# A cross-attention and FFN kernel on one core: weights loaded once, the last FFN in three rounds, another cyclic order of all engines

## The chip, the cores and the metric

One core of one Trainium2 chip runs the whole kernel. The metric is the device time of one execution in microseconds, the median of several runs.

## The reference

The input x and the context ctx are 64 batches of 64 x 256 (channels x positions), all f32. Everything outside this is left out here:

```python
xn  = layernorm(x)                                   # over the 256 positions
q   = einsum('oc,bcn->bon', Wq, xn)                  # 8 heads of 64
k,v = split(einsum('oc,bcm->bom', Wkv, ctx))
sim = einsum('bhdi,bhdj->bhij', q, k); attn = softmax(sim)
x   = x + einsum('oc,bcn->bon', Wout, attn @ v) + bout
n   = layernorm(x)                                   # 64*64 rows of 256
g, u = (n @ gate_w.T) * gate_s, (n @ up_w.T) * up_s  # 704 wide
out = x + ((silu(g) * u) @ down_w.T) * down_s
```

There is no scale in the softmax, and the FFN's weights are ternary with a scale for each row.

## The kernel before, in words

Two batches make a pair (a and b), 128 rows; there are 32 pairs, 0 to 31. Products are made in fp16 with the operand split in a rounded part (hi) and the rest (lo), so that most products have three passes. The attention's weights are folded once at the start: set_a (TensorE, line 687) makes Wk^T Wq for each head and split_a rounds it; set_t and wout_t transpose Wout; set_b (line 699) makes Wv^T Wout^T and split_b rounds it. weight_products (line 664) makes both. ffn:0 to ffn:5 transpose the FFN's weights, after ScalarE has scaled them (scale_gu, scale_d, line 908).

The items of one pair, with the engine and line that each shows in the profile:

- SP moves data: load_x (606), load_c (610), load_pair (614, x again for the residual), move (625 and 626, the rounded x and ctx from `stage` into `xc`), move_hi and move_lo (k's two parts into `km`), store (618). At the start SP also loads Wq (load_q, 646) and the up weights (592 to 596). ScalarE's queue loads Wkv and Wout (load_kvo, 888 to 893), the gate weights and the down weights.
- LayerNorm of x: stats, mean, eps, nmr on VectorE (1113 to 1125), rstd and the rests x_lo and c_lo on GpSimd (1291, 1279, 1286), xn, x_hi and c_hi on ScalarE.
- Keys: k (TensorE, 779 and 773; 8 matmuls), k_hi (ScalarE, a copy helper at 878), k_lo (VectorE, 1102). The row maxima: mx in four items per pair (733), each on two duos, max (VectorE, 1079), mt (transposes, 814) and max_row (ScalarE). `ones:0` to `ones:3` fill the rows of `km` that carry the maxima into the scores; two are ScalarE's, two VectorE's.
- Scores s:0 to s:3 per batch (721, 722; 8 matmuls), exp (ScalarE, 948), p_hi (ScalarE), p_lo (GpSimd, 1256). Values g (796, 802), g_hi, g_lo. av (756 to 758; 48 matmuls in 16 groups of three), rsum and norm (VectorE, 1089, 1096), sum (GpSimd, 1271), yt (transposes, 823), x2 (VectorE, 1135, residual).
- FFN: LayerNorm, xt (831), xt_hi, xt_lo (1155), gu (844: gu:0 has 48 matmuls, gu:1 18), tanh (1012), gate (1161), up (1170 to 1175), h_hi (ScalarE), h_lo (1184 to 1188), down (859, 17 matmuls), finish (VectorE, 1196), store. Two more rounds, 2 and 3, are the halves of round 0 with 24 matmuls each; the kernel before has their code and doesn't use it.

PSUM is four duos of two banks. The suffix of a TensorE item names its place: `/w3` is duo 3, `/w32` duos 3 and 2, `/f3` and `/h3` are duo 3 (and the order of the passes), `/n5` bank 5. Before an item TensorE waits for whoever reads what its banks held last (bank_free).

Every engine works through an order written out by hand: PE_BEFORE and so on up to the loop, then PE_ORDER and so on as the loop's body, then PE_AFTER. `@4` behind an item of the body is its lag: how many batches' or pairs' periods it lies behind the newest. The loop makes two periods in one turn, 20 in all; the orders before and behind it repeat nearly the same cycle for the rest of the 32 pairs. Each engine runs its queue in order, so an item that waits holds all behind it.

Of the kernel before, what the change touches and what calls it, by code (L numbers as in the profile page):

```python
# [74 lines left out]
SP_ORDER = orders("""
    move_hi:b@3 load_x@0 move_lo:a@3 load_pair@5 move_lo:b@3 store@7 load_c@1 move@2 move_hi:a@2
# [5 lines left out]
    s:1a.0/w1 s:1b.0/w3 s:0b.0/w0 mx:0a.1/w12 s:0a.0/w3 mx:0b.1/w20 g:b.1/h3 s:2b.0/w1 ffn:4.0/n0 mt:b.1/n1
    mx:1a.1/w12 av:1a.0/w3 ffn:1.0/w1 av:0b.0/w2 mt:a.1/n6 k:b.2/h0 s:3a.1/w3 s:2a.1/w1 mx:1b.2/w23 k:a.2/h0
    av:0a.0/w1 g:a.1/f2 s:1a.1/w3 s:3b.1/w1 s:1b.1/w0 mx:0a.2/w32 s:0b.1/w1 av:1b.0/w0 mx:0b.2/w23 g:b.2/h1
    s:0a.1/w0 s:2b.1/w2 ffn:5.0/n1 mt:b.2/n0 mx:1a.2/w23 ffn:2.0/w1 av:1a.1/w3 yt.0/n0 av:0b.1/w2 mt:a.2/n7
    k:b.3/f0 s:3a.2/w3 s:2a.2/w1 mx:1b.3/w23 k:a.3/h0 av:0a.1/w1 g:a.2/f2 s:1a.2/w3 s:1b.2/w0 s:3b.2/w1
# [1243 lines left out]
```

## Time and profile before

| | us |
|---|---|
| median of 3 runs | 875.01 (874.97 to 876.03) |
| the profiled execution | 874.44 |
| its span in the trace | 872.5 |
| TensorE busy in the span | 825.8 |
| ScalarE, GpSimd, VectorE busy | 764.8, 756.1, 749.8 |

The profile is of one execution. PE is TensorE's matmuls, PEld its weight loads, DVE VectorE, ACT ScalarE, POOL GpSimd, SPq and ACTq the DMA issues of SP and ScalarE. Loads and matmuls overlap, so that the sum of two groups can exceed the span. In a line of a timeline the bracket names the idle time of that engine just before, and who ended it; "issue" stands where no releaser is seen.

### The profile page before, as it was taken

What the parts mean: (1) busy time and instruction counts of PE and PEld (TensorE: products, weight loads), DVE (VectorE), ACT (ScalarE), POOL (GpSimd) and SP (SyncE); (2) the same over time, 40 slices, a digit from 0 to 9 for tenths busy, and PEclk for the clock granted to TensorE, in tenths of its full rate; (3) what the DMA queues carried; (4) which work ended last, traced back from release to release, by engine and by line L of the source; (5) the groups of instructions that cost most, each with busy time, mean ns of one, the idle gap of its engine ahead of it and who ended that gap; (6) DMA issues with size and microseconds to landing.
All of it is one profiled execution on the core that took longest, in us unless ns stands there. A gap on an engine that the chain in (4) does not pass through costs nothing.

```text
span 872.5 us, 32545 instructions
## 1 busy us (share of the span) xinstructions
PE 825.8 (95%) x12490; PEld 647.0 (74%) x12490; DVE 749.8 (86%) x1271; ACT 764.8 (88%) x1053; POOL 756.1 (87%) x577
## 2 busy tenths in 40 slices
...
GB/s 199 109 116 110 105 101 89 105 92 67 107 116 96 105 82 87 92 114 114 85 108 83 76 104 114 109 90 99 87 74 113 114 101 97 97 77 101 69 8 19
DMA packets 68142, 83.62 MB, mean 96 GB/s; under 512 B 13104, under 2 KB 39088, under 8 KB 68080
## 3 DMA queue, kind: packets, MB, share of 16 engines
...
q8 instruction: 44, 0.72, 0.4%
q14 instruction: 18, 0.15, 0.1%
...
## 4 chain that ended last, share of the span: by engine, by line
PE 54%; DVE 19%; issue 8%; POOL 8%; ACT 7%; DMA 3%; SPq 2%; DVEq 0%; ACTq 0%; POOLq 0%
PE duo L721 10%; PE duo L722 9%; DVE nmax L1079 7%; PE duo L859 6%; POOL p_lo L1256 5%; PE duo L733 5%; PE duo L756 4%; PE duo L758 3%; PE duo L757 3%; PE duo L844 3%; PE duo L802 3%; ACT p_f L948 3%; PE duo L779 2%; PE duo L796 2%; DVE late L1161 2%
## 5 line engine op out<-in xcount | busy, mean ns | idle before, releaser
L1256 POOL TENSOR_TENSOR p_lo<-p_f,p_hi 128x1024 f16<-128x1024 f32 x250 | 531.3, 2142 | 9.7 <-ACT p_hi L878 9.2
L1079 DVE TENSOR_REDUCE nmax<-duo 128x4 f16<-128x1024 f32 x256 | 308.0, 1220 | 52.0 <-PE duo L733 50.9
L948 ACT ACTIVATE p_f<-duo 128x1024 f32<-128x1024 f32 x256 | 252.5, 1032 | 26.2 <-PE duo L722 15.7
L878 ACT ACTIVATE p_hi<-p_f 128x1024 f16<-128x1024 f32 x256 | 265.0, 1062 | 0.4
L721 PE MATMUL duo<-xc,km 128*128 128x256 f16 x1024 | 237.2, 274 | 7.7 <-DMA km<-kk_hi 1.5
L722 PE MATMUL duo<-xc,km 72*128 72x256 f16 x1024 | 236.7, 273 | 0.0
L756 PE MATMUL duo<-g_hi,p_hi 128*128 128x65 f16 x2048 | 198.0, 194 | 1.5 <-DVE heads L1096 0.8
L757 PE MATMUL duo<-g_lo,p_hi 128*128 128x64 f16 x2048 | 197.9, 192 | 0.0
L758 PE MATMUL duo<-g_hi,p_lo 128*128 128x65 f16 x2048 | 197.8, 193 | 0.0
L756 PEld LDWEIGHTS duo<-g_hi,p_hi 128*128 128x128 f16 x2048 | 186.5, 97 | 5.0 <-DVE nmax L1079 1.1
L757 PEld LDWEIGHTS duo<-g_lo,p_hi 128*128 128x128 f16 x2048 | 186.1, 98 | 0.8
L758 PEld LDWEIGHTS duo<-g_hi,p_lo 128*128 128x128 f16 x2048 | 186.1, 97 | 0.0
L1271 POOL TENSOR_TENSOR heads<-heads 128x512 f32<-128x512 f32 x126 | 126.9, 1007 | 35.1 <-DVE heads L1096 32.2
L721 PEld LDWEIGHTS duo<-xc,km 128*128 128x128 f16 x1024 | 100.2, 98 | 51.4 <-ACT p_f L948 13.8
L844 PE MATMUL duo<-xt_hi,gu_hi 128*128 128x128 f16 x704 | 121.3, 219 | 1.2 <-DVE xt_lo L1155 1.0
L844 PE MATMUL duo<-xt_lo,gu_hi 128*128 128x128 f16 x704 | 121.0, 219 | 0.0
L844 PE MATMUL duo<-xt_hi,gu_lo 128*128 128x128 f16 x704 | 121.0, 219 | 0.0
L722 PEld LDWEIGHTS duo<-xc,km 72*128 72x128 f16 x1024 | 100.2, 98 | 15.3
L1096 DVE TENSOR_TENSOR heads<-duo,rsum 128x512 f32<-128x512 f32 x128 | 87.9, 688 | 5.8
L733 PE MATMUL duo<-kk_hi,xc 64*128 64x512 f16 x512 | 79.1, 388 | 10.4 <-ACT p_f L948 4.9
L1102 DVE TENSOR_TENSOR kk_lo<-duo,kk_hi 128x1024 f16<-128x1024 f32 x64 | 78.0, 1218 | 5.4 <-ACT kk_hi L878 3.6
L844 PEld LDWEIGHTS duo<-xt_hi,gu_hi 128*128 128x128 f16 x704 | 68.8, 98 | 13.6 <-issue 6.2
...
## 6 DMA issues: line engine op xcount, KB each, us to landing
km<-kk_hi SPq DMA_DIRECT2D x128, 256.0 KB, 3.9
km<-kk_lo SPq DMA_DIRECT2D x128, 128.0 KB, 2.4
xc<-stage SPq DMA_DIRECT2D x64, 128.0 KB, 2.4
c_in<-in_ctx_dram SPq DMA_DIRECT2D x32, 128.0 KB, 2.1
x_pair<-in_x_dram SPq DMA_DIRECT2D x32, 128.0 KB, 2.2
x_in<-in_x_dram SPq DMA_DIRECT2D x32, 128.0 KB, 2.1
...
out_dram<-late SPq DMA_DIRECT2D x32, 128.0 KB, 1.7
```

Source lines behind the costliest of these rows:

```text
L721: mm(o, km[:, slot, h % 2, 0, at:at + P], xc[:, slot, 1, :], start=True, stop=False)
L722: last = mm(o, km[0:D + H, slot, h % 2, 1, at:at + P], xc[0:D + H, slot, 0, :], start=False, stop=True)
L733: last = mm(duo[int(where[1 + odd])][:, hp * 512:(hp + 1) * 512], xc[part, slot, 1, it * P:(it + 1) * P], kk_hi[part, slot, 2 * hp:2 * hp ...
L756: mm(o, ph, gh, start=jt == 0, stop=False)
L757: mm(o[:, 0:D], ph, gl, start=False, stop=False)
L758: last = mm(o, pl, gh, start=False, stop=jt == IT - 1)
L844: last = mm(o, a[:, j, w, :], b[:, j, :], start=n == 0, stop=n == len(passes) - 1)
L878: return nc.scalar.activation(o, i, ACT.Copy)
L948: nc.scalar.activation(p_f[:, e.off % 2, u].rearrange("p h n -> p (h n)"), in_bank("s", e, u), ACT.Exp).then_inc(done["exp"], 1)
L1079: V.tensor_reduce(nmax[:, e.off % 2, it, 4 * odd:4 * odd + 4], in_bank("mx", e, it, odd).rearrange("p (h n) -> p h n", n=N), AX_X, ALU.max ...
L1256: G.tensor_tensor(row(p_lo[:, e.off % 2, u]), row(p_f[:, e.off % 2, u]), row(p_hi[:, e.off % 2, u]), ALU.subtract).then_inc(done["p_lo"], 1)
L1271: G.tensor_tensor(o, a, b, ALU.add).then_inc(done["sum"], 1)
```

## The change

The diff has three parts. The weights Wk and Wv, which were loaded twice each, side by side, are loaded once, and weight_products writes its two copies by two matmuls. For the last pair the FFN's round 0 is made as rounds 2 and 3, and down as 12 and 5 matmuls. All five engines get another body of the loop and other orders before and behind it; the items of a period are the same.

```diff
-        wk2, wv2 = raw(H // 2, 2, D), raw(H // 2, 2, D)
+        wk_sb, wv_sb = raw(H // 2, D), raw(H // 2, D)
...
                 for hp in range(H // 2):
-                    for odd in range(2):
-                        half, dst = slice(odd * D, (odd + 1) * D), tile_at(where)[:, odd * 512 + hp * D:odd * 512 + (hp + 1) * D]
-                        last = mm(dst, own[half, hp].rearrange("p a c -> p (a c)"), other[half, hp, :], start=True, stop=True)
+                    for copy_of in range(2):
+                        for odd in range(2):
+                            half, at = slice(odd * D, (odd + 1) * D), odd * 512 + hp * D
+                            last = mm(tile_at(where)[copy_of * D:(copy_of + 1) * D, at:at + D], own[half, hp, :],
+                                      other[half, hp, :], start=True, stop=True)
...
+KEEP = {}
+            def keep_busy(count_of, dst):
+                for _ in range(count_of):
+                    mm(dst[:, 0:512].rearrange("p (r n) -> p r n", n=P), ident16[:],
+                       ident16[:].unsqueeze(1).to_broadcast([P, 4, P]), start=True, stop=True)
...
                 bank_free(pe, e, at)
+                if isinstance(e.g, int):
+                    keep_busy(KEEP.get((item[0], item[1], item[2], item[3]), 0), tile_at(item[4]))
...
-                pe.wait_ge(ld_a, 3 * 16)
-                weight_products(wk2, wq_sb, where).then_inc(set_done["set_a"], 1)
+                pe.wait_ge(ld_a, 2 * 16)
+                weight_products(wk_sb, wq_sb, where).then_inc(set_done["set_a"], 1)
...
             def load_kvo(e, k):
-                for c in range(2):
-                    act.dma_start(wk2[:, :, c, :], kv[0]).then_inc(ld_a, 16)
+                act.dma_start(wk_sb, kv[0]).then_inc(ld_a, 16)
                 act.dma_start(wout_sb[0:D, :], wout).then_inc(ld_o, 16)
-                for c in range(2):
-                    act.dma_start(wv2[:, :, c, :], kv[1]).then_inc(ld_b, 16)
+                act.dma_start(wv_sb, kv[1]).then_inc(ld_b, 16)
...
             def silu_gate(pr, r):
                 dve.wait_ge(done["tanh"], count("tanh", pr, r))
+                if isinstance(pr.g, int) and 2 * pr.g + pr.off == NPAIR - 1:
+                    dve.wait_ge(done["up"], count("up", pr.back(1), 0 if r in WIDE else r))
```

The body of the loop (GpSimd's left out), and the pieces before and behind it of which the prediction speaks:

```diff
 PE_ORDER = orders("""
-    gu:0@6/w1 av:1a@4/w3 mt:b@3/n1 yt@5/n0 av:0b@4/w2 mt:a@3/n6 k:b@2/f0 s:3a@3/w3 s:2a@3/w1 mx:1b@2/w32 k:a@2/h0
-    av:0a@4/w1 g:a@3/h2 s:1a@3/w3 s:3b@3/w1 s:1b@3/w0 mx:0a@2/w32 s:0b@3/w1 av:1b@4/w0 g:b@2/f1 mx:0b@2/w23
-    xt@5/n0 down@6/n1 s:0a@3/w2 s:2b@3/w1 gu:1@5/n0 mx:1a@2/w23
+    s:1b@4/w2 av:1b@5/w1 mx:0a@3/w23 g:b@3/h0 s:0a@4/w1 xt@6/n4 down@7/n5 mx:0b@3/w31 s:2b@4/w2 gu:1@6/n0 yt@5/n1
+    mx:1a@3/w32 gu:0@6/w1 mt:b@3/n1 av:0b@4/w2 mt:a@3/n1 av:1a@4/w3 k:b@2/f0 s:1a@3/w2 s:3a@3/w1 s:2a@3/w3
+    mx:1b@2/w02 g:a@3/h1 av:0a@4/w3 s:3b@3/w2 s:0b@3/w0 k:a@2/f3
 ACT_ORDER = orders("""
-    g_hi:a@4 exp:1a@4 exp:3b@4 exp:1b@4 c_hi@2 xn@2 exp:0b@4 xn2@6 p_hi:1b@4 g_hi:b@3 xt_hi@6 p_hi:0b@4 x_hi@2
-    exp:0a@4 exp:2b@4 tanh:1@6 p_hi:1a@4 p_hi:2b@4 p_hi:0a@4 h_hi:1@6 tanh:0@6 p_hi:3b@4 max_row:b@3 max_row:a@3
-    h_hi:0@6 k_hi:b@2 exp:3a@3 exp:2a@3 p_hi:3a@3 k_hi:a@2 p_hi:2a@3
+    h_hi:1@6 max_row:b@3 tanh:0@6 p_hi:3b@4 max_row:a@3 xn@1 h_hi:0@6 k_hi:b@2 exp:1a@3 exp:3a@3 exp:2a@3
+    p_hi:3a@3 g_hi:a@3 p_hi:2a@3 exp:3b@3 x_hi@1 k_hi:a@2 exp:1b@3 exp:0b@3 xn2@5 p_hi:1b@3 g_hi:b@2 c_hi@0
+    xt_hi@5 exp:0a@3 p_hi:0b@3 p_hi:1a@3 exp:2b@3 tanh:1@5 p_hi:0a@3 p_hi:2b@3
 DVE_ORDER = orders("""
-    max:0b@3 g_lo:b@3 xt_lo@6 eps@1 max:1b@3 stats@0 finish@7 gate:1@6 max:3a@3 up:1@6 max:2a@3 h_lo:1@6 gate:0@6
-    rsum:1a@4 norm:1a@4 x2@5 up:0@6 rsum:0b@4 stats2@5 norm:0b@4 h_lo:0@6 k_lo:b@2 nmr@1 mean2@5 max:3b@2 max:2b@2
-    rsum:0a@4 eps2@5 norm:0a@4 k_lo:a@2 g_lo:a@3 max:1a@2 nmr2@5 max:0a@2 rsum:1b@4 norm:1b@4 mean@0
+    nmr2@6 norm:1b@5 max:0a@3 max:1a@3 g_lo:b@3 xt_lo@6 finish@7 max:0b@3 max:1b@3 gate:1@6 x2@5 up:1@6 max:3a@3
+    h_lo:1@6 stats2@5 max:2a@3 gate:0@6 nmr@1 rsum:0b@4 up:0@6 norm:0b@4 mean2@5 rsum:1a@4 eps2@5 h_lo:0@6
+    norm:1a@4 stats@0 k_lo:b@2 max:3b@2 mean@0 max:2b@2 rsum:0a@4 norm:0a@4 g_lo:a@3 k_lo:a@2 rsum:1b@4 eps@0
 SP_ORDER = orders("""
-    move_hi:b@3 load_x@0 move_lo:a@3 load_pair@5 move_lo:b@3 store@7 load_c@1 move@2 move_hi:a@2
+    load_x@0 move_lo:a@3 move_lo:b@3 load_c@0 move_hi:b@2 load_pair@4 store@6 move_hi:a@2 move@1
 PE_BEFORE = script("""
-    set_t.0/n3 set_a.0/w2 set_b.0/w3 k:b.0/f2 k:a.0/f1 mx:1b.0/w30 mx:0b.0/w02 mx:0a.0/w13 mt:b.0/n5 ffn:3.0/n0
+    set_t.0/n3 set_a.0/w2 set_b.0/w2 k:b.0/f3 k:a.0/h1 mx:1b.0/w20 mx:0a.0/w32 mx:0b.0/w10 mx:1a.0/w32 g:b.0/h0
 ACT_BEFORE = script("""
-    load_kvo.0 ones:0.0 c_hi.0 xn.0 x_hi.0 wout_t.0 load_gate.0 xn.1 load_down.0 k_hi:b.0 c_hi.1 xn.2 x_hi.1
-    k_hi:a.0 scale_gu.0 scale_d.0 max_row:b.0 ffn_hi:3.0 ones:1.0 g_hi:b.0 c_hi.2 ffn_hi:0.0 max_row:a.0 k_hi:b.1
+    ones:0.0 load_kvo.0 xn.0 c_hi.0 x_hi.0 c_hi.1 wout_t.0 load_gate.0 xn.1 ones:1.0 k_hi:b.0 k_hi:a.0 c_hi.2
+    x_hi.1 scale_gu.0 load_down.0 g_hi:b.0 c_hi.3 ffn_hi:0.0 max_row:a.0 k_hi:b.1 ffn_hi:3.0 max_row:b.0 exp:3a.0
...
 SP_BEFORE = script("""
+    load_x.0 load_c.0 load_q.0 load_x.1 load_c.1 load_x.2 move.0 load_c.2 load_up.0 load_c.3 move.1 move_hi:b.0
...
 PE_AFTER = script("""
-    av:1a.31/w0 av:0b.31/w2 av:1b.31/w1 xt.30/n1 down.29/n6 yt.31/n0 gu:1.30/n4 gu:0.30/w0 xt.31/n7 gu:0.31/w3
-    gu:1.31/n5 down.30/n2 down.31/n6
+    xt.31/n0 gu:2.31/n6 gu:3.31/n7 gu:1.31/n4 down.30/n5 down.31/n1 down:1.31/c1
 DVE_AFTER = script("""
-    nmr2.31 xt_lo.31 gate:1.30 gate:0.30 up:1.30 up:0.30 h_lo:1.30 h_lo:0.30 gate:0.31 up:0.31 gate:1.31 up:1.31
-    finish.30 h_lo:0.31 h_lo:1.31 finish.31
+    h_lo:0.30 finish.30 gate:2.31 up:2.31 gate:3.31 up:3.31 h_lo:2.31 gate:1.31 up:1.31 h_lo:3.31 h_lo:1.31
+    finish.31
```

Before, SP's order at the start was load_c.0 load_pair.0 load_x.0 load_q.0 load_x.1 load_up.0 load_c.1 load_x.2 move.0. VectorE's order before the loop began with ones, stats.0 stats.1 mean.0 mean.1 eps.0 nmr.0, and begins now with ones, stats.0 mean.0 eps.0 stats.1 nmr.0.

## Rows read from the trace of the kernel before

**Rows 1.** Page, part 1: busy us (share of the span) and instructions

```profile
PE 825.8 (95%) x12490; PEld 647.0 (74%) x12490; DVE 749.8 (86%) x1271; ACT 764.8 (88%) x1053; POOL 756.1 (87%) x577
```

**Rows 2.** Windows: length, busy PE, PEld, DVE, ACT, POOL, clock, DMA, GB/s

```profile
0.00:24.00 24.00, 9.04 (x70) 5.92 (x70) 8.62 (x23) 8.25 (x13) 6.90 (x17) 1.00 0.69 181
46.00:102.00 56.00, 49.88 (x693) 34.88 (x692) 47.74 (x70) 54.16 (x69) 51.60 (x38) 1.00 0.50 121
...
102.00:257.00 155.00, 151.33 (x2321) 118.49 (x2318) 134.69 (x227) 139.02 (x189) 142.57 (x107) 1.00 0.37 94
257.00:769.00 512.00, 504.11 (x7740) 398.59 (x7738) 453.08 (x780) 466.32 (x642) 476.43 (x361) 1.00 0.38 97
...
865.20:872.50 7.30, 2.69 (x17) 1.86 (x17) 2.16 (x6) 0.92 (x3) 0.00 (x0) 0.72 0.10 36
```

**Rows 3.** One line's instructions: x2, window 487 to 650

```profile
L1135 DVE SCALAR_TENSOR_TENSOR x<-duo,bout_col,x_pair x7: 475/475/476, 492.6 to 646.2; 128x256 f32<-128x256 f32 x7
```

**Rows 4.** Timeline, window 493 to 497.5: start, us, engine, line, operation [idle, releaser]

```profile
493.28 0.60 PE L779 MATMUL duo<-xc,a_hi 128*128 128x256 f16 x4
494.14 0.28 PE L721 MATMUL duo<-xc,km 128*128 128x256 f16 x1
...
494.37 1.02 ACT L878 ACTIVATE kk_hi<-duo 128x1024 f16<-128x1024 f32 x1
...
495.28 2.20 ACT L948 ACTIVATE p_f<-duo 128x1024 f32<-128x1024 f32 x2
495.34 0.10 PEld L721 LDWEIGHTS duo<-xc,km 128*128 128x128 f16 x1 [0.42 <-DVE late L1184]
...
495.42 1.23 DVE L1102 TENSOR_TENSOR kk_lo<-duo,kk_hi 128x1024 f16<-128x1024 f32 x1
...
496.63 0.12 PEld L733 LDWEIGHTS duo<-kk_hi,xc 64*128 64x128 f16 x4 [0.50 <-issue]
```

**Rows 5.** One line's instructions: first matmul line of attend, window 497.84 to 499.40

```profile
L756 PE MATMUL duo<-g_hi,p_hi x16: 192/193/198, 497.8 to 499.2; 128*128 128x65 f16 x16
```

**Rows 6.** Chain of waits, window 0 to 30: start, us, what

```profile
2.61 5.66 DMA x_in<-in_x_dram
...
11.99 0.50 SPq L625
...
13.90 5.72 DMA xc<-stage
```

**Rows 7.** Timeline of the start, window 0 to 24

```profile
4.88 2.00 ACT L878 ACTIVATE km<-ident 8x1024 f16<-8x1024 f32 x2
...
7.85 1.97 PE L669 MATMUL duo<-p_f 64*128 64x64 f32 x16
...
10.64 0.69 DVE L1055 TENSOR_TENSOR a_lo<-duo,a_hi 128x512 f16<-128x512 f32 x1
...
19.75 1.01 PE L779 MATMUL duo<-xc,a_hi 128*128 128x256 f16 x4 [6.42 <-DMA xc<-stage]
```

**Rows 8.** Page, part 6: DMA issues, KB each, us to landing

```profile
xc<-stage SPq DMA_DIRECT2D x64, 128.0 KB, 2.4
```

**Rows 9.** Chain of waits, window 855 to 872.5

```profile
859.45 3.85 PE duo L844 x66
863.29 1.87 PE duo L859 x17
...
866.78 0.29 DVE late L1188
...
867.21 2.70 PE duo L859 x17
```

**Rows 10.** Timeline of VectorE, window 862 to 870

```profile
862.96 0.69 DVE L1161 SCALAR_TENSOR_TENSOR late<-late,duo 128x512 f32<-128x512 f32 x1
...
864.28 0.41 DVE L1161 SCALAR_TENSOR_TENSOR late<-late,duo 128x256 f32<-128x256 f32 x1
...
865.37 0.42 DVE L1196 SCALAR_TENSOR_TENSOR late<-duo,x 128x256 f32<-128x256 f32 x1
```

More of the change, by code:

```diff
@@ L82 @@
[L82 to L86, printed above, removed]
@@ L129 @@
+    g_hi:a.8 exp:3b.8 k_hi:a.9 exp:1b.8 exp:0b.8 p_hi:1b.8 xn2.6 g_hi:b.9 xt_hi.6 c_hi.11 exp:0a.8 p_hi:0b.8
+    p_hi:0a.8 exp:2b.8 tanh:1.6 p_hi:1a.8 p_hi:2b.8
 """)
 DVE_BEFORE = script("""
-    ones:2.0 stats.0 stats.1 mean.0 mean.1 eps.0 nmr.0 eps.1 split_a.0 nmr.1 stats.2 mean.2 eps.2 nmr.2 stats.3
-    mean.3 split_b.0 eps.3 k_lo:b.0 max:3b.0 max:2b.0 k_lo:a.0 max:0b.0 max:1b.0 max:0a.0 max:1a.0 stats.4 nmr.3
-    ffn_lo:3.0 mean.4 eps.4 max:2a.0 max:3a.0 g_lo:b.0 ffn_lo:0.0 k_lo:b.1 ones:3.0 max:3b.1 k_lo:a.1 max:2b.1
@@ L139 @@
-    rsum:1b.1 norm:1b.1 max:0b.3 max:1b.3 g_lo:b.3 xt_lo.0 mean.7 x2.1 stats2.1 gate:1.0 max:2a.3 up:1.0 max:3a.3
-    h_lo:1.0 gate:0.0 rsum:1a.2 norm:1a.2 up:0.0 mean2.1 rsum:0b.2 eps.7 norm:0b.2 h_lo:0.0 k_lo:b.4 eps2.1
-    stats.8 max:3b.4 max:2b.4 rsum:0a.2 nmr.7 norm:0a.2 k_lo:a.4 g_lo:a.3 max:0a.4 max:1a.4 nmr2.1 rsum:1b.2
-    mean.8 norm:1b.2 max:0b.4 max:1b.4 g_lo:b.4 finish.0 xt_lo.1 eps.8 max:2a.4 gate:1.1 max:3a.4 up:1.1 x2.2
-    gate:0.1 up:0.1 rsum:1a.3 h_lo:1.1 norm:1a.3 rsum:0b.3 norm:0b.3 h_lo:0.1 stats2.2 k_lo:b.5 mean2.2 eps2.2
```

260 lines of the change are left out of this document (136 added, 124 removed).

## The prediction

> **What bounds the kernel now.** The busy line of the page [rows 1] comes first: TensorE 825.8 of 872.5 us, GpSimd, ScalarE and VectorE 86 to 88% each. No engine is idle enough to be forgotten, and TensorE is the one with the least left. The windows [rows 2] split this: in the 512 us of the loop TensorE is busy 504.11 us (98.5%), in the first 24 us only 9.04; from 46 to 102 us the bound is ScalarE, 54.16 of 56 us; in the last 7.3 us nothing is busy and the granted clock is 0.72. So three places can give time: the start, about 25 periods of one repeated order, and the end. The period is read from the residual sum x2, once per period: seven of them from 492.6 to 646.2 us [rows 3], so 153.6/6 = 25.6 us. Where TensorE stops inside a period shows in the timeline of one [rows 4]: the weight load of s:2a starts at 495.34 after 0.42 idle, released by h_lo (VectorE, late), and that of mx:1b at 496.63 after 0.50, which is 0.32 after the exponential that cleared its banks (495.28 + 1.03). The other engines' idle time costs nothing by itself; it is the slack that the new order spends.
>
> The profiled execution took 874.44 us, 0.57 below the median 875.01. I sum against 874.44 and add 0.57 at the end.
>
> **The loop.** The items of a period are the same in both orders on every engine, so TensorE's work, about 24 us, stays, and the changes between 64-row and 128-row matmuls are eight in both. What changes is who waits. Gone: the wait of s:2a for h_lo:0, which now has s:1a and s:3a ahead of it, and the wait of mx:1b for exp:3a, whose banks it no longer takes: 0.42 + 0.50 = 0.92 us a period [rows 4].
>
> New, each worked out from [rows 4] and [rows 5]:
> - A: k:a now stands last and takes duo 3, and mx:0a two items later takes duo 3 again, so it waits for k_hi:a and k_lo:a. Chain: k starts at 493.28 and k_hi at 494.37, at most 1.09 (0.97 if ScalarE is free); 1.02 for k_hi, 0.03 over to VectorE, 1.23 for k_lo, 0.05 to 0.32 back: 3.30 to 3.69. Cover: k 0.86 (493.28 to 494.14), s:1b 0.90 (495.34 to 496.13 and one more pitch), av:1b 16 groups of three from 497.8 to 499.2, 1.44 with the last group's pitch, and 0.1 for the change of rows: 3.30. A costs 0 to 0.39; I take 0.19, since neither queue has much ahead of these two.
> - B: mx:1a takes duos 3 and 2, s:2b wrote duo 2 with gu:1 and yt between. Chain: 1.10 to the exponential, 1.03, and the same 0.32 as above: 2.45. Cover 0.90 + 1.0 (18 matmuls at 3.85/66 [rows 9]) + 0.2 for two transposes and 0.1 for the change of rows (both estimates, from the 0.86 of k and its eight pitches) = 2.2. B costs 0.23, between 0 and 0.3.
> - C: mx:0b takes duos 3 and 1, s:0a wrote duo 1 with xt and down between. The cover (2.9) is longer than B's, but exp:0a stands behind three other ScalarE items: 0 to 0.24, I take 0.24.
> - Small: xt and max:0a for a bank, av:0a with exp:2a, mx:1b with k_lo:b: 0.2 together, between 0 and 0.35.
> Together 0.86 come and 0.92 go: a period of 25.55, for which I write 25.6, no change. The bounds are 0.3 less (all new waits near their lower ends) and 0.3 more. Times 25 periods: 0, from -7.5 to +7.5.
>
> ScalarE, VectorE and GpSimd keep their sums, and the c, x and xn roundings are made a period earlier (lags one less), so the moves of x and ctx have more time to land. SP passes load_pair and store behind move_hi:b, both with a period to spare. In 102 to 257 us TensorE idles 3.67 us [rows 2]; at the loop's share it would be 155 x 7.89/512 = 2.39. The excess is 1.3, and the earlier moves can save some of it: -0.7, from -1.3 to +1. The drain has the same items in nearly the same density: 0, plus or minus 1.5.
>
> **The start.** The chain of work [rows 6] goes through two transfers: x_in of the second pair, issued at 2.61, 5.66 us long, and the last move of x and ctx into xc, issued at 13.90, 5.72 long; k:b.0 starts at 19.75 [rows 7]. The edits: two 128 KB loads of ScalarE's queue go; x.0 is SP's first issue (0.74 instead of 1.66), and eps.0 and the normalisation stand ahead of the second pair's statistics. Now the other way: before, from landing (2.61 + 5.66 = 8.27) to the first move's issue at 11.99 [rows 6] were 3.7 us. After, x.0 lands between 0.74 + 0.4 + 2.4 = 3.5 (the unhurried 128 KB move of [rows 8]) and 0.74 + 5.66 = 6.4; but ScalarE fills its ones until 6.88 [rows 7] and only then makes xn, and xn, x_hi and x_lo follow one another at some 0.6 each, so the first move is issued between 8.9 and 10.1. Its four parts take 1.9 to the last issue, and landing 2.4 to 5.72: k:b.0 between 13.4 and 17.9. TensorE must have made set_a, its split and set_b by then. set_a takes 1.97 [rows 7]; set_b has moved from its own duo into set_a's and so stands behind split_a on VectorE, which ended 1.5 after set_a (11.33 against 9.82). With Wq landing at 7.8 as before: 7.85 + 1.97 + 1.5 + 1.97 = 13.3. That is just ahead of the move's landing, which covers it, so it costs nothing; with the earliest landing it would be the later of the two by nothing to speak of. But both products are now 16 matmuls each on 64x64 tiles instead of 8 on 64x128 (the row counts 16 for the 8 of before, two passes for each matmul of 4-byte values). Where two run at a time as in the row, each product takes 3.94, and k:b.0 starts at 17.3 at the earliest, 1.4 later than I take it: the sum would be 873.9. The Trainium skill, TensorEngine Tiling (Array Packing), section Tiling Modes, has it that 64x64 gives four independent tiles, which can load and multiply in parallel; by it each product would stay at 1.97 and the sum at 872.5; no row here shows four at a time. From the window 13.4 to 17.9 I take 15.9 for k:b.0, 3.9 less than 19.75.
> Does it last? ScalarE bounds 46 to 102 us, and its items there are the same. Ahead of it one filling of ones (2.00 us, as the first in [rows 7]) leaves the dense stretch behind scale_d and now stands ahead of k_hi:b.0, in the first 24 us where ScalarE is busy for 8.25 [rows 2]; up to 2 us of the gain rest on that alone. scale_d stands later, with the same work. I take -4.0, from -1 to -6.4.
>
> **The end.** Before, the chain [rows 9] is gate_up of pair 31 at 859.45 (66 matmuls, 3.85), down.30 (17, 1.87), then ScalarE and VectorE on h, then down.31 at 867.21, 2.70 long since the granted clock fell: 0.72 is the mean of the last stretch [rows 2], between the levels of 2.4 and 1.2 GHz, after TensorE had idled 2.1 us. The three rounds have the same 66 matmuls, and down.30 still ends at 865.16. What VectorE did meanwhile is in [rows 10]: gate:0.31 at 862.96, gate:1.31 at 864.28, and only then finish.30 at 865.37. After, finish.30 stands ahead of gate:2.31. It waits for down.30, and eleven VectorE operations (gates, ups, h_lo) queue behind it: from 865.7 the six halves at 0.42 each (a gate of 256 columns took 0.41), gate and up of round 1 at 1.05 (864.28 to 865.37), and its h_lo, the last in line, at 0.57 (two pieces, of which the chain shows one at 0.29): 4.1 in all, so h_lo:3 ends at 869.2 and h_lo:1 at 869.8. TensorE idles from 865.16 on, 4 us where it was 2.1, and down.31 can begin its 12 matmuls only at 869.3. At full pace (1.87/17 = 0.11 each) it ends at 871.1 (12 done at 870.6, then the 5), at twice that 873.1, against 869.91: +1.2 to +3.2. I take +2.2. The extra wait on up of pair 30 is met long before. keep_busy has an empty table and issues nothing.
>
> **Sum.** -4.0 (start) -0.7 (entry) + 0 (loop) + 0 (drain) + 2.2 (end) = -2.5: 871.9, and with 0.57 **872.5 us**.
>
> **Rivals.**
> 1. The loop's new waits stay near their lower ends, 0.3 off a period: 874.4 - 2.5 - 7.5 + 0.6 = 865. For it: A and B are differences of a few tenths between long sums, and both covers are TensorE work that cannot shrink. Against: GpSimd has 476.43 of 512 us [rows 2] and leaves 1.8 a period, so a p_lo that comes late eats it.
> 2. The other side: A, B and C at their upper ends, +0.25 a period (0.39 + 0.3 + 0.24 + 0.24 = 1.17 against 0.92): 872.5 + 6.2 = 878.7. It decides at mx:0a: as soon as k_lo:a on VectorE begins over 0.2 late, behind norm:0a or g_lo:a, the period passes 25.8, and each 0.1 there costs 2.5 us. For it: k_lo:a has two items in front of it on VectorE, and whatever TensorE has left in the period queues behind the blocked maxima. Against: those two items are short, 0.9 together.
> 3. The start's gain doesn't reach the end (ScalarE or the landing of the weights holds 46 to 102 us, or the products take twice as long): start -1, so 874.4 - 1 - 0.7 + 2.2 + 0.6 = 875.5, no change. That is also what an order which does less than it says would give.
>
> **Chances.** Forecast 0.40, rival 1 0.15, rival 2 0.25, rival 3 0.20. A measurement of this kernel can tell 0.2% (1.75 us) from no change. The forecast's own spread (870 to 875) lies mostly in faster: 0.31 of its 0.40, 0.08 in same; rival 1 is faster; rival 2 slower but for a small part; rival 3 is same in 0.12, slower in 0.06. Faster 0.47, same 0.23, slower 0.30. The range goes to rival 1's figure and past rival 2's: 865 to 880; the likeliest case alone 870 to 875.
>
> **What would show it.** Start: k:b.0 near 15.9 and x_in.0 landed by 6.4. Loop: seven x2 in the middle 25.6 apart; idle ahead of s:2a gone, new idle ahead of mx:0a and mx:1a of 0.2 each. End: finish.30 at the end of down.30 with gate:2.31 right after it, TensorE idle for 4 us, a granted clock under 0.72 in the last stretch. A period of 25.3 or 25.9, or a k:b.0 after 18 us, proves me wrong.

## The result, and the profile after

The changed kernel takes **891.84 us** (median of 4 runs, 890.42 to 898.08); the kernel before took 875.52 beside it. The ratio is 1.0195, with an interval of 1.017 to 1.022: slower by 16 us, where 872.5 was forecast, and outside the range. The profiled execution took 892.05 us.

The busy line of the page, which answers to [rows 1]; the line numbers of the changed kernel are some 12 to 14 higher:

```profile
PE 833.1 (94%) x12522; PEld 641.5 (72%) x12522; DVE 752.9 (85%) x1274; ACT 771.3 (87%) x1055; POOL 756.5 (85%) x577
```

The windows of the changed kernel, columns as in [rows 2]:

```profile
0.00:24.00 24.00, 9.40 (x110) 4.57 (x110) 14.69 (x26) 15.19 (x29) 7.24 (x17) 1.00 0.66 175
24.00:46.00 22.00, 16.58 (x120) 9.92 (x122) 14.19 (x16) 12.91 (x17) 4.19 (x3) 0.92 0.60 129
...
102.00:257.00 155.00, 148.94 (x2275) 114.83 (x2273) 130.79 (x223) 136.20 (x183) 137.58 (x101) 0.99 0.38 95
257.00:769.00 512.00, 503.87 (x7678) 392.58 (x7676) 450.40 (x775) 467.33 (x637) 473.75 (x359) 1.00 0.39 98
```

The second window of the kernel before was

```profile
24.00:46.00 22.00, 16.68 (x123) 9.66 (x124) 20.66 (x23) 21.71 (x37) 4.04 (x6) 1.00 0.43 108
```

In the first 24 us ScalarE works for 15.19 us where it had 8.25: the early start is there. It is gone by 46 us, when ScalarE has 28.1 us behind it against 30.0, and in two of the windows shown the granted clock is under 1.00, where the trace before has 1.00 in all of them. The window from 257 to 769 hides its loss: 503.87 us busy against 504.11, but with 62 matmuls fewer in it.

The start of the residual sum x2 marks the stretches better than fixed times, since there is one x2 for each pair in both. Its row in the middle of the loop, against [rows 3]:

```profile
L1147 DVE SCALAR_TENSOR_TENSOR x<-duo,bout_col,x_pair x7: 476/477/479, 496.3 to 651.0; 128x256 f32<-128x256 f32 x7
```

154.7/6 = 25.78 us a period, 25.6 before. With the same marks in all 32 pairs, and TensorE's idle time counted as the time from one item's start to the next's, less the shortest that such an item takes in the traces (a slow clock counts as idle so), the difference of 17.8 us between the spans (872.5 and 890.3) falls into four:

```
TensorE's idle time, us          before   changed   difference
start to x2.9                     55.7      63.6       +7.9
x2.9 to x2.25 (16 periods)        28.3      30.9       +2.6
x2.25 to x2.31 (drain)            10.4      14.7       +4.3
behind x2.31 (the end)             4.2       7.2       +3.0
```

How the loss is shared out depends on this count. The marks themselves lie at 313.4, 723.2 and 854.7 us before and at 316.0, 728.4 and 869.4 now: by them alone the four stretches are 2.6, 2.6, 9.5 and 3.1 us longer. The new order has made 4002 matmuls by x2.9 where the old one had made 4102; this work, some 5 us, is made up in the drain and counts as no one's loss above. The start's figure is also good to about 2 us only: x2.9 starts at 316.0, 317.9, 314.5 and 317.1 us in the traces of the changed kernel, e3, e6 and e10 (below), which differ in nothing ahead of it.

**The start.** TensorE's first items, in the timeline of 6 to 15 us:

```profile
6.78 1.13 PE L674 MATMUL duo<-p_f 64*64 64x64 f32 x32
12.41 1.13 PE L674 MATMUL duo<-p_f 64*64 64x64 f32 x32 [4.50 <-DVE a_lo L1067]
14.45 0.80 PE L791 MATMUL duo<-xc,a_hi 128*128 128x256 f16 x3 [0.91 <-DMA xc<-stage]
```

Each product takes 1.13 us for 32 passes where it took 1.97 for 16 [rows 7]; k:b.0 starts at 14.45 instead of 19.75, 5.3 us sooner. (The granted clock reads 1.00 here in both traces, but the pace is slow: the first four matmuls of k:b.0 take 1.01 us before [rows 7], and four like them 0.60 in the loop [rows 4].) The loss comes afterwards, and two places of it stand out. One is in the chain of waits at 100 to 113 us:

```profile
100.35 0.64 POOL stage L1293
101.05 0.47 SPq L628
...
105.27 1.48 SPq L609
106.79 0.59 SPq L636
107.43 5.30 DMA km<-kk_hi
...
112.86 0.27 PE duo L733
```

SP's queue stands at move.4 (L628) until GpSimd has made x_lo.4 at 101.0. Four issues of it, two of move_hi:b.3, and one of load_x.8 (L609, 1.48 us; the xn.6 that it needs had ended at 103.7) come before move_hi:a.3 at 106.79, whose transfer takes 5.3 us. ScalarE had k_hi:a.3 ready at 94.4. TensorE waits for km from 109.7 to 112.86 with s:3a.3. And behind the wait the clock falls, in the windows:

```profile
102.00:114.00 12.00, 8.86 (x183) 8.08 (x181) 9.77 (x22) 8.15 (x15) 11.83 (x7) 1.00 0.71 167
114.00:118.00 4.00, 4.00 (x23) 1.98 (x21) 1.27 (x5) 3.02 (x3) 1.72 (x3) 0.57 0.02 4
```

Four microseconds at 0.57, near the lower level of 1.2 GHz, with 23 matmuls. The other place is of the same kind, s:3a.0 at 35 us, in the timeline and the windows:

```profile
35.27 0.27 PE L733 MATMUL duo<-xc,km 128*128 128x256 f16 x1 [3.84 <-DMA km<-kk_lo]
```
```profile
36.00:38.00 2.00, 2.00 (x12) 1.43 (x11) 0.66 (x3) 1.02 (x1) 0.00 (x0) 0.51 0.42 106
```

From 38 to 40 us the granted clock is 0.64, then 1.00.

**The loop.** Waits of TensorE's weight loads in two neighbouring periods, in the timeline:

```profile
488.91 0.10 PEld L808 LDWEIGHTS duo<-b_lo,xc 64*128 64x128 f16 x2 [0.61 <-ACT p_f L960]
...
492.90 0.14 PEld L745 LDWEIGHTS duo<-kk_hi,xc 64*128 64x128 f16 x4 [0.38 <-issue]
...
495.80 0.14 PEld L745 LDWEIGHTS duo<-kk_hi,xc 64*128 64x128 f16 x4 [0.27 <-issue]
...
513.86 0.14 PEld L745 LDWEIGHTS duo<-kk_hi,xc 64*128 64x128 f16 x4 [0.21 <-issue]
...
516.35 0.20 PEld L843 LDWEIGHTS duo<-ident,xn 128*128 128x128 f32 x2 [0.42 <-issue]
```

They are g:b, mx:0b and mx:1a of one period, then mx:0a and xt of the next. The brackets are idle time of the loads, not what the item loses. Counted as above, from start to start less the shortest, and as the mean of the periods between x2.11 and x2.25, the items that change are:

```
us a period      before   changed
s:2a              0.29     0.00
mx:1b             0.45     0.10
mx:0b (C)         0.01     0.31
mx:1a (B)         0.10     0.24
mx:0a (A)         0.10     0.20    0.29 and 0.11 in turn
g:b               0.12     0.17    0.04 and 0.30 in turn
xt                0.10     0.16    0.32 and 0.00 in turn
all items         1.81     1.97
```

Of each mx row of the changed kernel some 0.10 is the change from 128-row to 64-row matmuls, which is no wait (mx:0a and mx:1a before had only that), and so is the 0.10 of xt and most of the 0.12 of g:b before. What is waiting is then 0.64 before (s:2a 0.29, mx:1b 0.35) and 0.78 now (C 0.21, B 0.14, A 0.10, g:b 0.17, xt 0.16). That is 0.14 of the 0.16 by which all items differ. The periods alternate, 25.88 and 25.67 us from x2 to x2.

**The end.** VectorE in the timeline, answering to [rows 10]:

```profile
879.94 0.42 DVE L1210 SCALAR_TENSOR_TENSOR late<-duo,x 128x256 f32<-128x256 f32 x1 [2.74 <-PE duo L871]
880.28 0.41 DVE L1175 SCALAR_TENSOR_TENSOR late<-late,duo 128x256 f32<-128x256 f32 x1
...
884.04 0.28 DVE L1202 TENSOR_TENSOR late<-duo,late 64x128 f16<-64x128 f32 x1
887.66 0.43 DVE L1210 SCALAR_TENSOR_TENSOR late<-duo,x 128x256 f32<-128x256 f32 x1 [3.34 <-PE duo L871]
```

finish.30 waits 2.74 us for down.30, the gates come only behind it, h_lo:1 ends at 884.3, and down.31 runs until 887.6 with the granted clock at 0.50 from 884 on.

### The profile page after: what moved, and what is told of

It reads as the page before. It is cut to its first block, busy times and chain, and to the rows that moved or that the text cites. A ratio compares the mean times of both kernels' runs of the same rounds, so it can differ in the third digit from the quotient of the medians.

```text
span 890.3 us, 32622 instructions
## 1 busy us (share of the span) xinstructions
PE 833.1 (94%) x12522; PEld 641.5 (72%) x12522; DVE 752.9 (85%) x1274; ACT 771.3 (87%) x1055; POOL 756.5 (85%) x577
## 4 chain that ended last, share of the span: by engine, by line
PE 73%; DVE 6%; issue 6%; ACT 4%; POOL 4%; DMA 3%; SPq 3%; ACTq 0%; DVEq 0%; POOLq 0%
PE duo L733 12%; PE duo L856 11%; PE duo L734 11%; PE duo L745 6%; PE duo L768 6%; PE duo L871 5%; PE duo L770 5%; PE duo L769 5%; DVE nmax L1091 3%; PE duo L791 3%; ACT p_f L960 3%; PE duo L814 3%; PE duo L785 2%; POOL p_lo L1270 2%; PE duo L808 1%
## 5 line engine op out<-in xcount | busy, mean ns | idle before, releaser
L1091 DVE TENSOR_REDUCE nmax<-duo 128x4 f16<-128x1024 f32 x256 | 304.1, 1214 | 42.5 <-PE duo L745 41.3
L733 PE MATMUL duo<-xc,km 128*128 128x256 f16 x1024 | 240.4, 276 | 9.7 <-DMA km<-kk_lo 4.3
L734 PE MATMUL duo<-xc,km 72*128 72x256 f16 x1024 | 239.8, 275 | 0.0
L768 PEld LDWEIGHTS duo<-g_hi,p_hi 128*128 128x128 f16 x2048 | 186.0, 97 | 18.2 <-ACT p_f L960 11.5
L1285 POOL TENSOR_TENSOR heads<-heads 128x512 f32<-128x512 f32 (+1 forms) x126 | 126.0, 1002 | 23.1 <-DVE heads L1108 19.1
L734 PEld LDWEIGHTS duo<-xc,km 72*128 72x128 f16 x1024 | 101.0, 99 | 14.5
L892 ACT ACTIVATE kk_hi<-duo 128x1024 f16<-128x1024 f32 x64 | 65.4, 1023 | 20.3 <-PE duo L785 18.1
```

Source lines behind the costliest of these rows:

```text
L733: mm(o, km[:, slot, h % 2, 0, at:at + P], xc[:, slot, 1, :], start=True, stop=False)
L734: last = mm(o, km[0:D + H, slot, h % 2, 1, at:at + P], xc[0:D + H, slot, 0, :], start=False, stop=True)
L768: mm(o, ph, gh, start=jt == 0, stop=False)
L892: return nc.scalar.activation(o, i, ACT.Copy)
L1091: V.tensor_reduce(nmax[:, e.off % 2, it, 4 * odd:4 * odd + 4], in_bank("mx", e, it, odd).rearrange("p (h n) -> p h n", n=N), AX_X, ALU.max ...
L1285: G.tensor_tensor(o, a, b, ALU.add).then_inc(done["sum"], 1)
```

## The experiments

Kernels of one job ran beside the kernel before (medians 874.6 to 875.5). The changed kernel's own runs lie 8 us apart, so a difference of 1 or 2 us between medians of four or five runs says little by itself; the traces carry the verdicts. Tokens in the diffs are pieces of the orders.

**e1: the km moves of pair 3 ahead of move.4 (changed kernel, SP).**
```diff
-move.4 move_hi:b.3 load_x.8 move_hi:a.3 move_lo:b.3
+move_hi:b.3 move_hi:a.3 move_lo:b.3 move.4 load_x.8
```


> The changed kernel, with move_hi:b.3, move_hi:a.3 and move_lo:b.3 ahead of move.4 and load_x.8 in SP's order. Theory (SP's queue in the start): move.4 waits for x_lo.4 on GpSimd until 101 us and holds the two move_hi behind it, so km lands at 112.7 and TensorE waits 3.3 us before s:3a.3, then runs some 2.5 us at half the clock. Then s:3a.3 starts near 110 and the kernel takes 3.5 to 5 us less than the changed one (about 887). Rival (the moves were late for another reason, the DMA's own 5.3 us, or ScalarE is the bound there anyway): s:3a.3 stays at 112 to 113, time within 1 us of 891.8.

890.48 us (887.1 to 891.0). The theory's move happened, its gain didn't. km was there in time, but the wait stood elsewhere, on ScalarE and then on TensorE:

```profile
107.81 0.42 ACT L892 ACTIVATE stage<-xn 128x256 f16<-128x256 f32 x1 [2.24 <-DMA xc<-stage]
```
```profile
110.19 0.29 PE L826 MATMUL duo<-ident,nmax 128*128 128x128 f16 x2 [2.03 <-DVE heads L1108]
```

x_hi.6 writes the slot of the stage buffer from which move.4 (now later) is read; ScalarE stood 2.24 us, and TensorE stood 2.03 at mt:a.3. The buffer has two slots, and the new orders round x a period earlier.

**e5: e1, and x_hi.6 later on ScalarE.**
```diff
-x_hi.6 h_hi:1.0 p_hi:2b.2 max_row:b.3 p_hi:0a.2 max_row:a.3 h_hi:0.0 k_hi:b.4
+h_hi:1.0 p_hi:2b.2 max_row:b.3 p_hi:0a.2 max_row:a.3 h_hi:0.0 k_hi:b.4 x_hi.6
```


> e1 with one more move: x_hi.6 on ScalarE behind k_hi:b.4 in place of ahead of h_hi:1.0. Theory, formed from e1's trace: SP's queue and the two slots of the stage buffer hold each other. x_hi.6 overwrites the slot that move.4 reads, so whichever of move.4 and the km moves goes last makes somebody wait; with x_hi.6 later neither waits, the stall of 2.2 us ahead of mt:a.3 and the half clock behind it (3 us) go, 3 to 4 us less than e1, about 886 to 887. Rival (ScalarE and GpSimd bound this stretch and TensorE only catches up there): the stall comes back a few items later, under 1 us against e1.

888.32 us (885.77 to 888.38), 3.5 below the changed kernel and outside its runs. TensorE in the window of 102 to 130 us, 24.62 us busy at a clock of 0.94 in the changed kernel, is now

```profile
102.00:130.00 28.00, 27.13 (x408) 20.61 (x409) 25.47 (x45) 25.70 (x35) 25.90 (x21) 1.00 0.46 114
```

with 408 matmuls for 369 and the clock held. x2.9 comes at 312.2 us, 3.8 earlier than in the changed kernel. The theory of SP's queue and the two slots stands. With SP's order alone (e1) the wait only moved; ScalarE's order alone was not run.

**e2: the km moves of pair 0 ahead of move.1 (SP).**
```diff
-move.1 move_hi:b.0 move_hi:a.0 move_lo:b.0 load_x.3 move_lo:a.0
+move_hi:b.0 move_hi:a.0 move_lo:b.0 move_lo:a.0 move.1 load_x.3
```


> The changed kernel, with the km moves of pair 0 (move_hi and move_lo, a and b) ahead of move.1 and load_x.3 in SP's order. Theory (SP's queue): move.1 waits for x_lo.1 and holds move_hi:b.0, whose k_hi was done at 17.1, until 23.2; without that the km of a.0 lands some 5 us earlier, s:3a.0 starts near 31 in place of 35.3 and the clock doesn't fall behind it; but k:b.1 and what follows it waits for move.1, which is 4 to 5 us later: net 1 to 4 us less than the changed kernel. Rival (the down weights' load on ScalarE's queue, issued at 19.6, holds the DMA engines): the km transfers take over 6 us at any place and the time stays within 1 us.

892.36 us (889.87 to 893.39), no gain. The wait of s:3a.0 went (33.3 instead of 35.3), and k:b.1 waited 1.86 and k:b.2 2.17 us for the moves of x and ctx that are now last. Nor was the slow pace avoided: the matmuls of s:3a.0 take 0.42 us each where those of the changed kernel began with 0.27, although the granted clock of this stretch reads 1.00. As in e1: SP issues each part in 0.6 us, eight for the km of a pair and four for its xc, and which one is first only says who waits.

**e9: the down weights' load early on ScalarE's queue, as before the change.**
```diff
-load_gate.0 xn.1 ... scale_gu.0 load_down.0 g_hi:b.0
+load_gate.0 load_down.0 xn.1 ... scale_gu.0 g_hi:b.0
```


> The changed kernel, with load_down.0 behind load_gate.0 on ScalarE's queue, as before the change. Theory (contention): the 704 KB of the down weights, issued at 19.6 instead of 12.9, take the DMA engines while the moves of pair 1 and the km of pair 0 are in flight, so that the last km part issued at 28.6 lands at 35.2; with the load early that part lands 2 to 4 us sooner, s:3a.0 starts at 31 to 33 and no half clock follows: 2 to 5 us less than the changed kernel if k:b.0 isn't held up, which then lies at up to 16.5 in place of 14.5. Rival (the km moves are late by SP's order alone): s:3a.0 at 34 to 35, time unchanged.

891.74 us (889.43 to 894.29), no gain. The contention is real and only moves: s:3a.0's wait for km fell from 3.84 to 0.71 us and the half clock behind it went, but k:b.0 started at 16.67 instead of 14.45, since the load lay over move.0 again, and k:b.2 waited 1.72 us.

**e3: finish.30 behind the gates on VectorE.**
```diff
-finish.30 gate:2.31 up:2.31 gate:3.31 up:3.31 h_lo:2.31 gate:1.31 up:1.31
+gate:2.31 up:2.31 gate:3.31 up:3.31 gate:1.31 up:1.31 finish.30 h_lo:2.31
```


> The changed kernel, with finish.30 behind gate and up of all three last rounds on VectorE, as before the change. Theory (my prediction's step for the end): VectorE stood behind finish.30 for 3 us; now the gates run while TensorE does gate_up and down.30, down.31 starts 2.5 to 3.5 us earlier after x2.31, and the clock falls less; the kernel takes 3 to 5 us less than the changed one, about 888. Rival (the chain gate, up, h_hi, h_lo, down is bound by hand-overs between the engines, not by finish.30): under 1 us.

890.13 us (888.49 to 892.36), 1.7 below the changed kernel where 3 to 5 were expected. From x2.31 to the last finish 16.6 us in place of 18.2, and down.31 starts 0.8 us sooner where 2.5 to 3.5 were expected. The reason is in ScalarE's timeline:

```profile
881.93 0.39 ACT L892 ACTIVATE late<-duo 128x256 f16<-128x256 f32 x1 [2.54 <-PE duo L871]
882.22 0.38 ACT L1024 ACTIVATE late<-duo 128x256 f32<-128x256 f32 x1
```

h_hi:2.31 waits for down.30 and holds tanh:1.31, whose gu:1.31 had ended at 880.0, 2.2 us before.

**e6: e3, and tanh:1.31 ahead of h_hi:2.31 on ScalarE.**

```diff
-tanh:2.31 tanh:3.31 h_hi:2.31 tanh:1.31 h_hi:3.31
+tanh:2.31 tanh:3.31 tanh:1.31 h_hi:2.31 h_hi:3.31
```


> e3 with one more move: tanh:1.31 on ScalarE ahead of h_hi:2.31. Theory, from e3's trace: VectorE's gates were freed, but h_hi:2.31 waits for down.30 and held tanh:1.31 behind it on ScalarE, so gate:1.31 waited until 11.3 us after x2.31; with both out of the way down.31 starts 11.9 to 12.1 us after x2.31 (14.4 in the changed kernel, 13.6 in e3, 12.5 before) and ends near 14, 4 us earlier than in the changed kernel: 887 to 888. Rival (the clock or the hand-overs set the end): down.31 starts after 13 us and the gain is under 2 us.

888.59 us (886.34 to 890.07). down.31 starts 11.9 us after x2.31 and ends at 13.9, against 14.4 and 18.2; in the trace the end is 4.3 us shorter, and shorter than before the change (15.25 from x2.31 to the last finish, 13.9 here). The chain now goes through h_lo and one pass of 17 matmuls at near full clock:

```profile
879.00 0.77 DVE late L1198 x2
...
879.90 2.03 PE duo L871 x17
```

**e12: the old orders, the weights once, and the last FFN in three rounds as the change orders it.**

```diff
 PE:  -gu:0.31/w3 gu:1.31/n5 down.30/n2 down.31/n6
      +gu:2.31/n6 gu:3.31/n7 gu:1.31/n5 down.30/n2 down.31/n3 down:1.31/c3
 DVE: -gate:0.31 up:0.31 gate:1.31 up:1.31 finish.30 h_lo:0.31 h_lo:1.31
      +finish.30 gate:2.31 up:2.31 gate:3.31 up:3.31 h_lo:2.31 gate:1.31 up:1.31 h_lo:3.31 h_lo:1.31
 ACT: -tanh:0.31 tanh:1.31 h_hi:0.31 h_hi:1.31
      +tanh:2.31 tanh:3.31 h_hi:2.31 tanh:1.31 h_hi:3.31 h_hi:1.31
```


> The orders of the kernel before and the weights once (e4), with the last FFN in three rounds in the changed kernel's own order of the end: finish.30 ahead of the gates, h_hi:2.31 ahead of tanh:1.31. Theory: this part alone costs the 3 us of my prediction's last step against e4, since down.31 starts near 14.4 us after x2.31 in place of 12.5 and its matmuls run at half the clock: 875.5 to 877. Rival (with the other orders in the drain VectorE has slack enough): within 1 us of e4, 872.8.

875.66 us (873.89 to 877.71), 2.9 above e4 (below): this part alone costs what the end costs in the changed kernel, and uses up e4's gain (ratio to the kernel before 1.0014, 0.9999 to 1.003). Its last down has

```profile
867.52 3.80 PE duo L872 x17
```

against, in e4's trace,

```profile
866.59 2.03 PE duo L862 x17
```

The same down.31 took 2.70 in the kernel before [rows 9], after the same idle time of TensorE (2.06 us from down.30's end): there the granted clock fell, in e4 it stayed at 1.00. So 0.7 us of the end is the clock's, and differs between executions of one order.

**e4: the kernel before with the weights' part alone** (the diff's hunks on wk_sb, weight_products, set_a, set_b and load_kvo).

> The kernel before, with only the weights' part of the change: Wk and Wv loaded once, 16 matmuls on 64x64 tiles for each product. Theory: the four tiles run side by side, set_a and set_b take 2.0 us each as before, two loads less make the second x_in land up to 1 us earlier: 0 to 1.5 us less than before (874 to 875.5). Rival (only two of four run at a time, products take 3.9 us each): k:b.0 up to 2 us later, 875.5 to 877.5.

872.78 us (871.6 to 873.97, 10 runs), ratio 0.998 (0.997 to 0.9991). This part is a gain, a little more than the 0 to 1.5 us expected.

```profile
6.82 1.13 PE L671 MATMUL duo<-p_f 64*64 64x64 f32 x32 [0.46 <-DMA p_f<-in_L_xattn_Wq_dram]
```

By what way the 1.8 us come is not shown. In the one trace x2.9 is only 0.4 us earlier than before, and 0.7 more come at the end, from the clock just told. The start is not steady either: k:b.0 begins at 18.80 us in e4 and at 20.64 in e8, which has the same start.

**e8: the old orders with the weights once and e6's end.** It is e12 with finish.30 behind the three gates and ups, and tanh:1.31 ahead of h_hi:2.31.

> The orders of the kernel before, with the weights loaded once, and the last FFN in three rounds with the order of e6's end (gates ahead of finish.30, tanh:1.31 ahead of h_hi:2.31). Theory: of the change's three parts only the new orders cost time; this keeps the gain of e4 (1.8 us) and takes 1 to 1.5 us more off the end since down.31 starts 0.5 us earlier and ends 1.3 earlier: 871 to 872 against 874.6. Rival (a third round costs hand-overs as much as it hides): equal to e4, 872.8, or above.

872.60 us (871.25 to 874.76, 12 runs), ratio 0.9975 (0.9964 to 0.9986). It beats both kernels and equals e4: the end is 0.5 us shorter in the trace, which the medians can't show.

**e7: k:a ahead of s:0b in the loop.**
```diff
 PE:  -s:0b@3/w0 k:a@2/f3                  +k:a@2/f3 s:0b@3/w0
 ACT: -x_hi@1 k_hi:a@2 exp:1b@3 exp:0b@3   +k_hi:a@2 x_hi@1 exp:0b@3 exp:1b@3
```


> The changed kernel with k:a ahead of s:0b in TensorE's body of the loop, and on ScalarE k_hi:a ahead of x_hi and exp:0b ahead of exp:1b. Theory (waits A and g:b's for exp:0b make the period): k_lo:a ends earlier than mx:0a needs it and exp:0b is a microsecond earlier for g:b; of the 0.59 us of those two stalls 0.1 to 0.3 a period go (k:a itself now waits for norm:0a, and mx:0a for exp:1b), the period falls from 25.78 to 25.5 to 25.7: 2 to 5 us less in the loop. Rival (GpSimd or ScalarE is the real limit of the loop, TensorE's stalls only move): period 25.78 again.

899.86 us (898.09 to 901.28): slower by 8, which neither theory had. (exp:0b.8 ahead of the loop was moved in the same way.) The period is (658.3 - 501.5)/6 = 26.13 us:

```profile
L1148 DVE SCALAR_TENSOR_TENSOR x<-duo,bout_col,x_pair x7: 477/479/479, 501.5 to 658.3; 128x256 f32<-128x256 f32 x7
```

Of the two waits at which the edit was aimed g:b's went (0.17 us a period); mx:0a's grew from 0.20 to 0.32, now for exp:1b (0.10 of either is the change of rows). What took their place stands first at k:a itself:

```profile
515.07 0.33 PEld L792 LDWEIGHTS duo<-xc,a_hi 128*128 128x128 f16 x4 [0.51 <-DVE heads L1109]
```

k:a takes duo 3, which av:0a wrote and norm:0a (VectorE, `heads`) reads; it now comes before norm:0a is done and loses 0.35 us a period (0.31 and 0.39 in turn), as much as the 0.35 by which the period grew. The expectation names this wait, but gives it no price. A smaller one is on VectorE and ScalarE:

```profile
519.38 0.21 DVE L1102 RECIPROCAL rsum<-duo 128x8 f32<-128x8 f32 x1 [1.05 <-PE duo L771]
...
519.86 0.21 DVE L1164 TENSOR_SCALAR nmr<-mv,rstd 128x1 f32<-128x1 f32 x1 [0.25 <-issue]
```
```profile
520.11 0.60 ACT L1013 ACTIVATE xn<-x,nmr,rstd 128x256 f32<-128x256 f32 x1 [0.91 <-DVE nmr L1164]
```

nmr2, which needs nothing of av, stands behind rsum:1b, which waits for av:1b; ScalarE idles 0.91 us for it (0.24 in the changed kernel), and its row up to exp:0a, for which mx:0b waits, is late. mx:0b loses 0.36 where it lost 0.31. The same place exists in the changed kernel, and f1 tests it.

**f1: nmr2 ahead of rsum:1b (changed kernel, VectorE's loop and the item before it).**
```diff
-nmr2@6 norm:1b@5 ... k_lo:a@2 rsum:1b@4 eps@0
+norm:1b@5 ... k_lo:a@2 nmr2@5 rsum:1b@4 eps@0
```


> The changed kernel, with nmr2 ahead of rsum:1b in VectorE's body of the loop. Theory: in every second period VectorE stands at rsum:1b for av:1b, nmr2 comes 0.3 us late for xn2, and all of ScalarE behind it up to exp:0a, which mx:0b waits for; with nmr2 ahead the long periods (25.95 between two k:b) shrink by 0.2 to 0.3, the short ones stay: the mean period falls by 0.1 to 0.15 from 25.775, 2 to 3 us less than the changed kernel. Rival (the wait of mx:0a for k_lo:a sets the period, and mx:0b's only takes up the slack): mean period 25.77 again.

888.23 us (886.19 to 890.42). The seven x2 now go from 496.0 to 650.0, 25.67 a period in place of 25.78:

```profile
L1149 DVE SCALAR_TENSOR_TENSOR x<-duo,bout_col,x_pair x7: 477/478/479, 496.0 to 650.0; 128x256 f32<-128x256 f32 x7
```

The long periods fell by 0.2 and the short ones stayed, as the theory has it: mx:0b, which lost 0.32 in every second period, loses 0.10 there. It accounts for 0.10 of the 0.165 us a period, some 2 us of the 3.6 by which the medians differ.

**e10: av:0a.30 earlier in the drain.** 
```diff
 PE:  -av:0b.30/w2 s:2a.31/w3 s:1a.31/w0 s:3a.31/w2 av:0a.30/w3 av:1b.30/w0
      +av:0b.30/w2 av:0a.30/w3 s:2a.31/w0 s:1a.31/w2 s:3a.31/w3 av:1b.30/w0
 DVE: -norm:0b.30 gate:0.28 up:0.28 r_lo:3b.30 h_lo:0.28 rsum:0a.30 norm:0a.30
      +norm:0b.30 rsum:0a.30 norm:0a.30 gate:0.28 up:0.28 r_lo:3b.30 h_lo:0.28
```

> The changed kernel, with av:0a.30 ahead of s:2a.31, s:1a.31 and s:3a.31 on TensorE (duos passed round to fit) and rsum:0a.30, norm:0a.30 ahead of gate:0.28 on VectorE. Theory: in the drain GpSimd idles from 839.8 to 845.6 for norm:0a.30, which stands behind av:0a.30, and its p_lo:0b.31 then makes av:0b.31 wait 1.6 us at 859; with av:0a.30 earlier the sums and p_lo of pair 31 end 2 us sooner and that stall goes: 1 to 2.5 us less than the changed kernel. Rival (TensorE's own work bounds the drain): under 0.5 us, within what runs differ.

891.11 us (890.62 to 894.18), no gain, and in the trace TensorE's idle time in the drain is 1.1 us longer. GpSimd's idle time ahead of its sums split into 3.12 and 3.90 us where it was one of 5.79; p_lo:0b.31 came no sooner.

**e11 and f2: several together.** e11 has the edits of e5, e6, e9 and e10, f2 those of e5, e6, e9 and f1.

> The edits of e5, e6, e9 and e10 together: move.4 and x_hi.6 later, both tail moves, the down weights early, av:0a.30 earlier. Theory (the losses at the start, in the drain and at the end are separate stalls of single places): they add up, 3.5 + 3.3 + 2 to 4 + 1 to 2.5, so 878 to 882; what then stays above 872.6 is the loop's 3.3 and the rest of the start. Rival (each mended stall only uncovers the next): 884 to 887.

> The edits of e5, e6, e9 and f1 together, without e10's. Theory (separate stalls add): 891.8 - 3.5 - 3.3 - 0 to 2 - 2 to 3: 880 to 883, with TensorE's idle time up to 257 us back at the kernel before's, and what is left above it in the loop and the drain. Rival (they don't add): 884 to 886, as e11.

e11: 886.33 us (882.78 to 887.25), with its rival. f2: 882.67 us (880.14 to 883.71), 9.2 below the changed kernel, of 10.4 that e5, e6 and f1 gave one by one: these three nearly add up (e9's edit gave nothing alone). It is still above the kernel before, ratio 1.0079 (1.0061 to 1.0098). By the idle count f2 is 5.4 us behind it at x2.9, 1.1 in 16 periods, 4.2 in the drain, and 1.3 ahead at the end. The two traces also show one reason why such kernels spread over microseconds. In e11 s:3a.0 waited 2.07 us, in f2 2.73; the window from 37.5 to 39.5 us then has, first in e11 and then in f2,

```profile
37.50:39.50 2.00, 2.00 (x17) 0.94 (x16) 1.27 (x2) 2.00 (x3) 0.00 (x0) 1.00 0.27 70
```
```profile
37.50:39.50 2.00, 2.00 (x11) 1.16 (x11) 0.00 (x0) 1.07 (x2) 0.00 (x0) 0.50 0.17 46
```

a granted clock of 1.00 with 17 matmuls, and of 0.50 with 11. x2.9 comes at 309.9 us in e11 and at 313.6 in f2.

## Why the prediction was wrong

- **The start, wrong in sign** (-4.7 with the entry, +7.9 measured). The products and k:b.0 were on the good side: 14.45, between the bounds 13.4 and 17.9. The Trainium skill, TensorEngine Tiling (Array Packing), section Tiling Modes, has four independent tiles for 64x64; the trace agrees, with 1.13 us for a product, and the bound of 3.94 us that I worked out for two at a time is refuted. It is also less than the 1.97 that four at a time was to give: a weight load of these products took 223 ns as a median, and 330 before. What failed is the step "Does it last?": I checked that ScalarE's items in the dense stretch were the same, and never walked SP's queue through it. I wrote that earlier roundings give the moves "more time to land" and that SP passes its items "with a period to spare", from the loop's order alone. In the order written out ahead of the loop, move.4 stands in front of move_hi:b.3 and a.3 and waits for x_lo.4; with the two stage slots that cost 3.5 us (e1 and e5). The stall at 35 us has the same queue and the down weights' transfer in it, and was moved but not removed (e2, e9). The other 4 us of the start stay open.
- **The clock.** I priced it at the end alone. Behind the two stalls of the start (3.84 and 3.14 us in the trace) stood 4 us each at a mean granted clock of 0.57, which no term of the sum had; each 4 us cost some 1.7.
- **The loop, a size** (0 taken, 2.6 in 16 periods, 3.3 in 20; inside the bounds of 7.5). The new waits stand where A, B and C put them and are together no dearer than the 0.86 of the sum, 0.78: A 0.18 for 0.19, but only in every second period, B 0.14 for 0.23, C 0.21 for 0.24, xt, which was among the small ones, 0.16, and g:b's wait for exp:0b, which I had not, 0.17. The mis-sized term is what was to go: 0.92, read from the idle time of two weight loads, where the items lost 0.64. The changes of rows are twelve a period by the orders, not eight, but the same number in both. Rival 2 put the decision at mx:0a and k_lo:a; f1 shows that 0.10 of the 0.165 hung on nmr2 behind rsum:1b on VectorE, by way of mx:0b.
- **The drain** (0, plus or minus 1.5, +4.3 measured) was not worked out at all, only called "nearly the same density". Its items stand otherwise in every queue: fourteen waits of 0.2 to 0.6 us where there were eight, and three of 1.5 to 1.6 (1.4, 1.0 and 0.7 before), are the loss. The one that I tried, e10, isn't it; which order would mend it is open.
- **The end, right** (+2.2, between 1.2 and 3.2; +3.0 measured, e12 alone +2.9, of which up to 0.7 by the clock of the old end). finish.30 ahead of the gates, 4 us of idle TensorE and the half clock came as worked out. That ScalarE holds tanh:1.31 in the same way I had not seen (e3, e6).
- Rival 3's point, that the start's gain would be used up, came true and went on past zero; none of the cases had a start that came out worse than the old one, and the drain had a bound of 1.5 us. That is why the range was too short.
